# Weight folding, buffer clearing and three centred images of the attention made inside the feed-forward before it; convolution steps moved between VectorE's waits

### What is the reference?

```python
h = L0_tok(x)        # 7-tap depthwise convolution, 192x192 pointwise product, layer norm, relu
h = h + L0_attn(ln(h))   # 12 heads of full width: softmax(Q Q^T), values, W_o; minus an average of wte
h = h + L0_ffn(ln(h))    # 192 -> 768 -> 192 with gelu; the first 6 rows go through gated experts
h = h + L1_attn(ln(h))   # 12 heads of 16 features: q, k, v, softmax, W_out
h = h + L1_ffn(ln(h))    # 192 -> 768 -> 192 with gelu
```

### What does the change do?

In mixing, the convolution of images 2 and 3 (run 1, 12 steps) is dealt out anew: five steps stand before the statistics of image 1, one after those of image 0, two before the second statistics of image 1, and the last four between the second and the third row maximum of image 0. None is left between the first and the second, and none behind `scale_0(1, 1)`. On TensorE 22 transposes of the identity into an unused bank stand before the first scores.

In feed-forward 0, TensorE folds the weights at steps 11 and 12 in the bank of the class tokens, ScalarE copies them at steps 12 and 13, GpSimd clears the buffers and takes the reciprocal roots of images 0 to 3, and VectorE takes the variances of images 0 to 3 and centres images 0 to 2 at the ends of steps 13, 14 and 15. The attention phase then begins with the transpose of image 0.

```diff
             ln1_b(0, 0)
+            convolve(1, 3, 5)
             ln1_a(1, 1)
             ln2_a(0, 0)
-            convolve(1, 3, 4)
+            convolve(1, 5, 6)
             ln2_b(0, 0)
             ln1_b(1, 1)
...
+            convolve(1, 6, 8)
             ln2_a(1, 1)
...
             row_max(0, 0, 0)
-            convolve(1, 4, 6)
             row_max(0, 0, 1)
-            convolve(1, 6, 8)
+            convolve(1, 8, TAP_STEPS)
             row_max(0, 0, 2)
             low_part(1, 1)
             scale_0(1, 1)
-            convolve(1, 8, TAP_STEPS)
             inverse_sum(0, 0)
...
             transpose_xn(0, 0, False)
+            for _ in range(22):
+                nc.tensor.transpose(ring[0][:, 0:L], ident[:], ident[:])
             scores(0, 0)
... (feed-forward 0: GpSimd, behind its last add_b2)
+                for i in range(XBUF):
+                    nc.gpsimd.memset(xp[i][:], 0.0).then_inc(set_up, 1)
+                    pool.wait_ge(set_up, 2 * i + 1)
+                    nc.gpsimd.memset(xp[i][:, :, :, ONE], 1.0).then_inc(set_up, 1)
+                nc.gpsimd.memset(keep["att_nmax"][:], 0.0).then_inc(set_up, 1)
+                for k in range(AHEAD + 1):
+                    pool.wait_ge(var_ready, k + 1)
+                    nc.gpsimd.tensor_tensor(a_rstd[:, k % 2:k % 2 + 1], a_mv[:, k % 2, 1:2], nhalf[:],
+                                            ALU.pow).then_inc(a_rstd_ready, 1)
... (VectorE)
+            def variance(k):
+                nc.vector.bn_stats(a_stats[:], h[:, k, :])
+                dve.drain()
+                nc.vector.bn_aggr(a_mv[:, k % 2], a_stats[:]).then_inc(aggr_step, 1)
+                dve.wait_ge(aggr_step, k + 1)
+                nc.vector.tensor_scalar(a_mv[:, k % 2, 1:2], a_mv[:, k % 2, 1:2], EPS_LN, None, ALU.add).then_inc(var_ready, 1)
+
+            def centre_heads(k):
+                dve.wait_ge(set_up, 2 * XBUF + 1)
+                dve.wait_ge(a_rstd_ready, k + 1)
+                q = k % 2
+                nc.vector.tensor_scalar(xp[k][:].rearrange("l g p d -> l (g p) d")[:, :, 0:HD],
+                                        h[:, k, :].rearrange("l (i d) -> l i d", i=H), a_mv[:, q, 0:1], a_rstd[:, q:q + 1],
+                                        ALU.subtract, ALU.mult).then_inc(xp_ready, 1)
...
+                if first and u == NPAIR - 3:
+                    dve.wait_ge(res_stored, 16 * NCLS)
+                    variance(0)
+                    variance(1)
+                if first and u == NPAIR - 2:
+                    centre_heads(0)
+                    centre_heads(1)
+                    variance(2)
+                if first and u == NPAIR - 1:
+                    centre_heads(2)
+                    variance(3)
... (ScalarE, at the end of its step)
+                if first and u == FOLD_AT + 1:
+                    act.wait_ge(aqk_in_bank, 1)
+                    nc.scalar.activation(aqk[:].rearrange("m g l -> m (g l)"), cls_ps[:, 0:GR * 128], ACT.Copy,
+                                         scale=SCALE).then_inc(aqk_ready, 1)
+                if first and u == FOLD_AT + 2:
+                    act.wait_ge(mvo_in_bank, 1)
+                    nc.scalar.activation(mvo[:, 0, :], cls_ps[:, 0:D], ACT.Copy)
+                    nc.scalar.activation(mvo[0:PACK[1], 1, :], cls_ps[0:PACK[1], D:2 * D], ACT.Copy)
... (TensorE, at the end of its step; FOLD_AT is 11)
+                if first and u == FOLD_AT:
+                    fold_scores()
+                if first and u == FOLD_AT + 1:
+                    fold_outputs()
...
+            def fold_scores():
+                pe.wait_ge(att_in, 16 * ATT_LOADS)
+                pe.wait_ge(res_ready, 1)
+                for g in range(GR):
+                    ins = nc.tensor.matmul(cls_ps[:, 128 * g:128 * g + 128], att["wq"][:, g, :], att["wk"][:, g, :],
+                                           start=True, stop=True)
+                ins.then_inc(aqk_in_bank, 1)
+
+            def fold_outputs():
+                pe.wait_ge(aqk_ready, 1)
+                for t, n in enumerate(PACK):
+                    for g in range(GR):
+                        ins = nc.tensor.matmul(cls_ps[0:n, D * t:D * t + D], att["wv"][:, g, 128 * t:128 * t + n],
+                                               att["wo"][:, g, :], start=(g == 0), stop=(g == GR - 1))
+                ins.then_inc(mvo_in_bank, 1)
... (attention phase: the same fold, copies and clearing are gone)
-        FIRST, LAST = -5, B + 3
+        FIRST, LAST = -3, B + 3
...
-                if t == FIRST:
-                    dve.wait_ge(set_up, 2 * XBUF + 1)
-                if 0 <= t + 4 < B:
+                if AHEAD <= t + 4 < B:
                     centre(t + 4)
...
-                if 0 <= t + 5 < B:
+                if AHEAD < t + 5 < B:
                     variance(t + 5)
```

More of the change, by code:

```diff
@@ L861 @@
 ROWS = 4
+XBUF, AHEAD = 5, 3
 GR = H // ROWS
@@ L982, in feed_forward_phase @@
             res_stored = sem("res_stored")
+            set_up = sem("set_up")
+            aqk_in_bank = sem("aqk_in_bank")
+            mvo_in_bank = sem("mvo_in_bank")
+            aqk_ready = sem("aqk_ready")
+            a_stats, a_mv, a_rstd, xp = keep["att_stats"], keep["att_mv"], keep["att_rstd"], keep["att_xp"]
+            aggr_step, var_ready = keep["att_aggr_step"], keep["att_var_ready"]
+            a_rstd_ready, xp_ready = keep["att_rstd_ready"], keep["att_xp_ready"]
+            aqk, mvo = keep["att_aqk"], keep["att_mvo"]
         block = ctx.enter_context(nc.Block())
@@ L988, in feed_forward_phase @@
         LOW_AT, HIGH_AT = UNIT0 + NEXP, UNIT0 + NEXP + 1
+        FOLD_AT = HIGH_AT + 2
         @block.sync
@@ L1442, in attention_phase @@
         GL = GR * L
[L1443 to L1447, removed]
+        KBUF = 3
+        stats, mv, rstd, xp = keep["att_stats"], keep["att_mv"], keep["att_rstd"], keep["att_xp"]
         kt = [sb(f"kt{i}", [128, GR, L]) for i in range(KBUF)]
@@ L1450, in attention_phase @@
         qm = sb("qm", [128, GR, L])
-        nmax = sb("nmax", [L, GR, ROWS, 32])
+        nmax = keep["att_nmax"]
         probs_t = [sb(f"probs_t{q}", [L, ROWS, GL]) for q in range(2)]
@@ L1456, in attention_phase @@
         ot = [sb(f"ot{q}", [128, 2, L]) for q in range(2)]
-        aqk = sb("aqk", [128, GR, 128])
-        mvo = sb("mvo", [128, 2, D])
+        aqk, mvo = keep["att_aqk"], keep["att_mvo"]
         bank = psum("bank", [128, 8, BANK])
@@ L1466, in groups @@
             return bank[:, b, 0:GL].rearrange("m (g l) -> m g l", g=GR)
-        set_up = sem("set_up")
         ff_in = sem("ff_in")
@@ L1474, in attention_phase @@
         STORED = B - 4 * PAIR
[L1475 to L1478, removed]
+        aggr_step = keep["att_aggr_step"]
+        var_ready = keep["att_var_ready"]
+        rstd_ready = keep["att_rstd_ready"]
+        xp_ready = keep["att_xp_ready"]
         x_in_bank = sem("x_in_bank")
@@ L1525, in pre_rstd_of @@
                                         ALU.pow).then_inc(pre_rstd_ready, 1)
[L1527 to L1532, removed]
+            for k in range(AHEAD + 1, B):
                 rstd_of(k)
@@ L1661, in pre_double_ends @@
                 nc.scalar.activation(pre_xf[u][:, :, D:2 * L], pre_xf[u][:, :, L:D], ACT.Copy).then_inc(pre_ends_ready, 1)
[L1663 to L1667, removed]
             for t in range(FIRST, LAST):
@@ L1690, in _ @@
         def _(pe):
[L1691 to L1700, removed]
             def scores(k):
@@ L1741, in transpose_x @@
             def transpose_x(k, scored):
-                if k == 0:
-                    pe.wait_ge(aqk_ready, 1)
-                    pe.wait_ge(mvo_ready, 2)
                 pe.wait_ge(xp_ready, k + 1)
@@ L1810, in pre_turn @@
                 ins.then_inc(pre_x_in_bank, 1)
-            fold_weights()
             for t in range(FIRST, LAST):
@@ L1875, in program @@
         keep["cls_res"] = sb("cls_res", [3 * B, 2, D])
+        keep["att_stats"] = sb("stats_a", [L, 6])
+        keep["att_mv"] = sb("mv_a", [L, 2, 2])
+        keep["att_rstd"] = sb("rstd_a", [L, 2])
+        keep["att_xp"] = [sb(f"xp{i}_a", [L, GR, ROWS, 32]) for i in range(XBUF)]
+        keep["att_nmax"] = sb("nmax_a", [L, GR, ROWS, 32])
+        keep["att_aqk"] = sb("aqk_a", [128, GR, 128])
+        keep["att_mvo"] = sb("mvo_a", [128, 2, D])
+        for name in ("aggr_step", "var_ready", "rstd_ready", "xp_ready"):
+            keep[f"att_{name}"] = ctx.enter_context(nc.semaphore(f"{name}_a"))
         with ExitStack() as classes:
```

### Where does the old version spend its time?

How to read it: one execution, slowest core, us unless ns; L and a number is a source line. 1 busy time by engine, 2 the same in 40 slices (tenths; PEclk the granted TensorE clock), 3 DMA queues, 4 the chain that set the end, 5 groups by cost and what they waited for, 6 DMA issues and landing times. The chain is left out here.

```text
span 990.8 us, 23830 instructions
## 1 busy us (share of the span) xinstructions
PE 937.1 (95%) x9172; PEld 827.1 (83%) x9172; DVE 746.1 (75%) x2231; ACT 587.7 (59%) x1826; POOL 354.5 (36%) x279
## 2 busy tenths in 40 slices
PE   1889999999999999999999899997999999899997
PEld 1668888888888887888878899996888888699997
DVE  6897888888888867866845866573788888687874
ACT  2565775756756746576565466352566666475563
POOL 2356578667655443544622221121111112011110
PEclk9899999999999999999999999997999999999999
DMA  8558968977870000000004700002000000000100
GB/s 187 106 145 169 179 120 175 177 147 156 169 148 6 2 1 2 1 2 2 1 2 85 193 1 2 1 5 59 2 3 2 3 3 3 1 18 25 33 25 32
DMA packets 29131, 59.24 MB, mean 60 GB/s; under 512 B 3430, under 2 KB 20890, under 8 KB 28764
## 3 DMA queue, kind: packets, MB, share of 16 engines
q0 software_dynamic: 7056, 38.54, 19.7%
q1 hardware_dynamic: 21964, 19.18, 8.0%
HBM read 54.27 MB, written 3.15 MB: 58 GB/s over the span
## 5 line engine op out<-in xcount | busy, mean ns | idle before, releaser
L612 ACT ACTIVATE probs<-s_ps,nmax 128x128 f32<-128x128 f32 x384 | 141.1, 434 | 2.6 <-DVE nmax L411 2.4
L606 ACT ACTIVATE probs_t<-ring 128x512 f32<-128x512 f32 x96 | 50.4, 598 | 130.5 <-PE ring L760 130.5
L1229 ACT ACTIVATE gf_f<-hid_ps_f,b 128x256 f32<-128x256 f32 x192 | 79.5, 465 | 79.3 <-PE hid_ps_f L1308 78.0
L284 POOL TENSOR_TENSOR rstd<-mv,nhalf 128x1 f32<-128x1 f32 x32 | 59.8, 1869 | 161.3 <-DVE mv L373 161.3
L411 DVE CUSTOM_DVE_ANT_0 s_ps<-s_ps,mask 128x128 f32<-128x128 f32 x384 | 99.0, 321 | 15.8 <-PE s_ps L734 14.7
L298 POOL TENSOR_TENSOR probs<-probs,rinv 128x1536 f32<-128x1536 f32 x32 | 91.6, 2861 | 47.6 <-DVE rinv L419 47.6
L612 ACT ACTIVATION_READ_ACCUMULATOR probs<-s_ps,nmax 128x1 f32 x384 | 105.6, 275 | 0.0
L357 DVE SCALAR_TENSOR_TENSOR conv<-x_pad,taps,conv 96x512 f32<-96x512 f32 (+1 forms) x108 | 103.9, 982 | 2.0 <-ACT conv L628 2.0
L1028 POOL TENSOR_TENSOR rstd_f<-mv_f,nhalf 128x2 f32<-128x2 f32 x28 | 28.3, 1012 | 192.2 <-DVE mv_f L1071 192.2
L620 ACT ACTIVATE g<-ring 128x512 f32<-128x512 f32 (+1 forms) x160 | 92.9, 608 | 0.8 <-PE ring L774 0.8
L1089 DVE TENSOR_TENSOR gl_f<-gf_f,gh_f 128x512 fp32r<-128x512 f32 x96 | 66.0, 694 | 35.0 <-ACT gh_f L1234 33.9
(11 more groups left out here) (215 smaller groups left out, 2579.3 us busy)
## 6 DMA issues: line engine op xcount, KB each, us to landing
wte_acc<-in_wte POOLq DMA_DIRECT2D x49, 768.0 KB, 10.0
cls_a<-in_a SPq DMA_DIRECT2D x10, 576.0 KB, 11.1
out<-h SPq DMA_DIRECT2D x16, 192.0 KB, 2.0
x_pad<-in_x SPq DMA_DIRECT2D x2, 768.0 KB, 15.6
g<-in_w_o SPq DMA_DIRECT2D x1, 1152.0 KB, 5.7
g<-in_w_o SPq DMA_DIRECT2D x2, 576.0 KB, 9.3
raw<-in_ffn_w SPq DMA_DIRECT2D x2, 576.0 KB, 5.5
x_pad<-in_x SPq DMA_DIRECT2D x4, 192.0 KB, 6.7
```

The costliest lines, as they stand in the source:

```text
L612: ins = nc.scalar.activation(probs[:, q, i, :], s_ps[:, j, L * (i % HG):L * (i % HG) + L], ACT.Exp, bias=nmax[:, q, i:i + 1], scale=-1.0, ...
L1229: ins = nc.scalar.activation(gf[:, c, :], hid_ps[i][:, T2 * (c % 2):T2 * (c % 2) + T2], ACT.Gelu, bias=b1[:, c:c + 1])
```

### How long did it take before?

| | before |
|---|---|
| median of 3 runs | 992.52 us (990.61 to 993.79) |
| the profiled execution's own time | 992.63 us |
| its span in the profile | 990.8 us |
| TensorE matmuls busy | 937.1 us (95%) |
| VectorE busy | 746.1 us (75%) |
| ScalarE busy | 587.7 us (59%) |
| GpSimd busy | 354.5 us (36%) |
| mean granted TensorE clock | 0.984 |

### Faster or slower?

Run time went down by 0.55%.

| | before | after |
|---|---|---|
| median | 992.16 us (990.61 to 994.41, 15 runs) | 987.12 us (983.54 to 989.78, 15 runs) |
| ratio of the times | | 0.9945, 95% interval 0.9933 to 0.9957 |
| the profiled execution's own time | 992.63 us | 986.65 us |
| its span | 990.8 us | 984.8 us |
| TensorE matmuls busy | 937.1 us | 935.9 us |

By the ratio the change takes off 5.5 us (4.3 to 6.7); the two medians differ by 5.0. The profiled execution after is 6.0 us shorter than the one before, a little more than that.

The account below looks back on a forecast made before the run. TensorE was taken to have hardly a gap in the steady parts, so only two prologues give time: 3.0 + 0.8 + 1.8 = 5.6 us, a little held back, giving 987.5 us, range 984 to 990.5 us.

Parts of the forecast that it names:

- the split into two prologues: Mixing's start: 3.0 us of waits and 0.8 us of clock; the attention's start: 1.8 us net.
- The main wait: Mixing, before the pointwise product of image 2: TensorE waits 2.39 us for the convolution, counted as on the path.
- the 22 transposes: Mixing, before the first scores: they fill a wait and earn nothing else, since the row maxima wait for VectorE anyway.
- the clock term: Mixing: a shorter TensorE stop may lift the clock of the following 8 us; 0.8 of a possible 2.2 us counted.
- the late addition: Feed-forward 0, step 14: VectorE's centrings and variance delay the addition the last projection waits for, costing 0.8 us.
- 3.0 us of waits: Mixing's prologue: waits of 2.39 and 0.89 us in a row, 3.3 us, counted as 3.0.
- ScalarE's wait of 0.89 us for a row maximum: Mixing: the second group of exponentials waits behind two convolution steps; counted as on the path, 0.89 us.
- 0.3 us for the norm of image 2: Mixing: deducted because image 2's norm still queues behind GpSimd's probabilities, 3.3 us becoming 3.0.
- 5.4 us from the first transpose: Attention's start: with fold, clearing and norm done, the first transpose moves from 685.93 to 680.56, gaining 5.4 us.
- 2.8 us for the fold inside the full feed-forward: Feed-forward 0: the fold now takes time in TensorE's full part, costing an estimated 2.8 us at full clock.
- The strongest way to the other side: Mixing's gain absorbed by VectorE's convolution steps, attention costs 8 us against 5.4: about 995.5 us; chance of slower 0.03.

### Why was the prediction right, and where a step of it was not?

**Outcome.** 987.5 us was forecast, between 984 and 990.5; 987.12 us was measured, a ratio of 0.9945 (0.9933 to 0.9957). The direction, the size and the split into two prologues held. The main wait was put on the wrong engine, the 22 transposes were put at nothing and are not, the clock term earned nothing where it was counted, the late addition was sized at twice what it cost, and 0.7 us in feed-forward 1 was missing. These errors partly cancel, so that the closeness of the total is in part luck.

**The main cause is mixing's prologue.** Before, the convolution steps of images 2 and 3 stood between row maxima, and four of them ahead of VectorE's reciprocal and of TensorE's pointwise product. Dealt out to VectorE's idle stretches, with the 22 transposes, they alone took the kernel from 992.01 to 988.12 us, ratio 0.9954 (0.9936 to 0.9972). I had put 3.0 us of waits and 0.8 us of clock on it, 3.8 in all; the two medians differ by 3.9.

I had added ScalarE's wait of 0.89 us for a row maximum and TensorE's of 2.39 us for the convolution, as two waits in a row on one path, less 0.3 us for the norm of image 2 behind GpSimd's probabilities. The first is on the path. The second is not, as it stands: TensorE's product of image 2 came 3.7 us earlier and that of image 3 6.6 us, and TensorE then waited 1.92 us for the norm of image 2, which had not gained as much. The path goes from the last exponential through VectorE's reciprocal and GpSimd's scaling of the probabilities to that norm, and on it the four convolution steps cost their own 1.7 us (the reciprocal came 1.9 us behind the last exponential before, and comes 0.1 us behind it now). 1.0 us from the exponentials and 1.7 us from these steps are the 2.7 us that the change gives at the reciprocal; another 0.2 us stand already at the first convolution steps (9.55 against 9.77 us). All 2.9 us are kept up to the addition of image 0 (59.21 against 62.13 us), 21.8 us behind the reciprocal in both. Nothing was absorbed by VectorE's later convolution steps.

**"The 22 transposes earn nothing" was wrong.** I had argued that the row maxima behind the first scores wait for VectorE anyway. They do, at 30.8 us with and without them. What I had not followed was the work behind the scores on TensorE. With the transposes the first 24 matmuls of the scores took 2.50 instead of 4.11 us, near the 2.17 us that the same 24 take at full clock at 37.55 us; image 1 was transposed 1.75 us earlier; GpSimd scaled it before VectorE's convolution steps and not during them, and these took 1.67 instead of 2.29 us. The kernel without the transposes took 988.52 instead of 987.12 us, and the other pair that differs in them alone 991.27 and 989.17 us. The intervals of each pair overlap a little, but both pairs agree, and so do their executions of equal mean clock (at 0.990, 986.65 to 987.12 us with them and 987.50 to 988.15 us without). Of these 1.4 to 2.1 us the traces show 0.5 to 0.6; the rest is open.

The Trainium skill, "SBUF — State Buffer", section "SBUF: two separate sides", says that a VectorE operation with two inputs in SBUF and a GpSimd operation that reads SBUF take a shared pair of ports in turns, whole instruction by whole instruction. The trace agrees: those four steps grew by 0.62 us where GpSimd was still busy for 0.83 us after they could have begun. It agrees the other way round too: with the transposes GpSimd's scaling took 2.58 instead of 1.90 us, and for the first 0.83 us of it VectorE was still at its split of the weights, an operation with two inputs in SBUF (28.26 to 30.82 us).

So the 3.8 us forecast for the new order of the convolution were met only with the help of a term put at nothing. The order by itself, with the transposes in both kernels, took 989.17 to 987.12 us, and without them in either 991.27 to 988.52 us: 2.1 and 2.8 us, of which the traces show 1.9 to 2.0 at the reciprocal.

**The attention's part, term by term.** Forecast: 5.4 us from the first transpose, less 2.8 us for the fold inside the full feed-forward, less 0.8 us for a late addition, 1.8 us net. Measured alone: 992.01 to 991.27 us, ratio 0.9988 (0.9977 to 0.9998), 1.2 us.
- The first transpose came 1.47 us behind the last pair's addition and not 6.84: 5.4 us, as forecast. The stretch to the attention's first addition is 6.1 us shorter in the profiles; the other 0.7 us go with the clock, since behind its first transpose TensorE was at 1.2 GHz for 10.2 us and not for 12.5.
- The fold cost 2.65 us between the starts of its matmuls and of those behind them, near the forecast of 2.8. With the fold moved alone, steps 12 to 15 took 29.60 instead of 26.92 us, 2.7 us.
- The late addition was sized too high, at 0.8 us. The wait of the last projection grew from 1.41 to 1.77 us, 0.36 us; the two centrings and the variance took 1.3 us (672.23 to 673.54) and not 1.7. The two variances at step 13 make an addition late by 0.5 us as well, but TensorE doesn't wait for that one: with clearing and norms moved alone, steps 12 to 15 together took 27.31 instead of 26.92 us, 0.4 us in all.
- Missing from the sum: feed-forward 1 takes 107.3 us from its first to its last addition in all six kernels that carry any of the attention's part, and 106.6 in the two that do not. TensorE is busy for all of the difference (105.96 against 105.24 us, with as many matmuls at full clock in both), mostly in the first part of the projection (34.2 against 33.8 us) and in one of the five groups of the hidden units (23.3 against 23.0); a pair of images takes 7.43 and 7.46 us in turn instead of 7.36 and 7.44. These 0.7 us are measured, their cause is not found; one thing that the six have in common is that the attention's tiles are allocated outside its phase, which wasn't tried by itself.

**The attention's gain needed both halves.** Two chains of nearly the same length led to its first transpose: the fold with its copies (last copy from 685.52 to 685.84 us) and clearing, variance, root and centring (ended 685.43 us). With the fold moved alone the first transpose came 6.39 us behind the addition instead of 6.84, and the kernel took 992.02 us, 5 us more than with both. With clearing and norms moved alone it came 7.15 us behind it, and the kernel took 991.16 us, 4 us more than with both. Which of the two ends last is close enough for the clock to decide: in the kernel with mixing alone, whose attention is that of before, TensorE kept its full clock for most of the fold, and the first transpose waited for the centring and came 6.49 us behind the addition. A part of the 5 and 4 us is clock as well: with either half alone TensorE was at 1.2 GHz for 17.1 us at the start of the attention, and in all four kernels with both halves for 10.2 us. Either half moved without the other is worse than moving neither: mixing's part alone took 988.12 us. That both are needed the forecast took as given, and rightly, since the last copy and the last centring stood 0.4 us apart in the profile before.

**Clock.** I had counted 0.8 us for a shorter stop of TensorE in mixing, in the 8 us behind the product of image 2. The clock there did rise: before, TensorE stood 2.39 us and then had a granted clock of 0.50 from 40 to 46 us; after, the product and the scores of image 1 ran at full clock, and 0.50 was granted from 46.5 to 49.5 us, behind the wait of 1.92 us. It earned nothing up to the addition of image 0, since the 21.8 us from the reciprocal to there did not change. Over 42 to 50 us the granted clock was 0.72 before and 0.79 after.

Further on, the clock differs between executions. After the change TensorE ran at 0.68 of its clock at 65 to 70 us, and the step there took 77.71 - 59.21 = 18.50 us against 16.95 before; at the averaging step it ran at full clock and took 18.42 us against 20.09. A kernel with the very same mixing code had it the other way round: 1.00 and 16.95 us, then 0.66 and 20.04 us. Each such stretch is worth about 1.6 us, and where it falls changes between executions of the same code. It is behind most of the spread of the times after, 983.54 to 989.78 us: the three executions with a mean granted clock of 0.986 took 989.45 to 989.78 us, the four with 0.988 took 987.99 to 988.37, the three with 0.990 took 986.65 to 987.12, and the four with 0.993 or 0.994 took 983.54 to 985.37. So the 6.0 us between the two profiled executions is not the effect.

The clock also has a part in the effect itself. The mean over the 15 executions after is 0.990, that over 24 of the kernel before 0.986. Executions of the kernel before with 0.988 took 991.05 to 991.94 us and those with 0.990 took 991.34 to 991.48: at the same mean clock the changed kernel is on average 3.3 and 4.5 us faster, and not 5.0. How much of the rest the change itself brings about, through shorter waits of TensorE, is not shown. The Trainium skill, "TensorE: Matmul & The Clock Gate", section "What's actually happening", says that the gate runs free of the kernel, so that the same kernel changes clock at other places from run to run; the two kernels with the same mixing code, one with its slow stretch at 65 to 70 us and the other with one at 364 to 369 us, agree.

**The strongest way to the other side,** 995.5 us, assumed that mixing's lead would be absorbed and the attention cost more than it gave. Neither happened: each part alone was faster than before, by 4.6 and 1.2 us.

### What carries over to other kernels?

A prologue's start is held by the latest of its chains. Before moving one of them, read when each of the others ends: here each half of the move alone gained nothing to speak of at that start, and one of them cost 2.7 us of TensorE's time elsewhere.

The engine that waits longest need not be on the path. TensorE's wait of 2.39 us ended with the same VectorE steps that held the reciprocal, and it was the reciprocal that set when the first image was done. Ask of every step that is moved what stands behind it on its own engine.

Filling a wait with work whose own row maxima or sums wait for another engine can still pay, through what that engine's neighbours do next. Follow every consumer of the earlier result before calling a term nought.

Where slow clock stretches of 1.6 us come and go between executions, a part of 1 us is not read from two traces. Time it alone, in many executions, and compare those with the same mean granted clock.

### What did the runs show of the hardware?

The granted clock in the rows isn't to be trusted at the very start. The first 24 matmuls of the scores took 4.11 us in the kernel before at 24.93 us, where the rows grant 1.00, and again 4.11 us at 42.07 us, where they grant 0.50; at full clock they take 2.17 us. With 22 transposes ahead of them they took 2.50 us.

Two executions with the same mixing code had TensorE at 1.2 GHz for part of two different steps, 300 us apart.

At the start of the attention TensorE was at 1.2 GHz for 10.2 us in the four kernels where its first transpose came 1.5 us behind the last addition, and for 13.7 to 17.1 us in the four where it came 6.4 to 7.2 us behind it.

Matmuls of a steady feed-forward became slower by 0.7 us in 107 us at full clock with its own code unchanged (106.61 and 106.64 us in two kernels, 107.30 to 107.35 us in six). Other tiles and its place in the program had changed; which of these does it is open.
